# Expert stage issued by pairs of units, with the transposed tile read in place by TensorE

**Profile.** The page is one execution under the profiler, slowest core; times in us unless marked ns, Lnnn a source line. Parts: engine busy times, 40 slices in busy tenths (PEclk is TensorE's granted clock), DMA queues, the critical chain, the costliest instruction groups (busy, mean ns, idle before and its releaser), DMA issues.

```text
span 393.0 us, 8949 instructions
## 1 busy us (share of the span) xinstructions
PE 307.7 (78%) x2109; PEld 264.9 (67%) x2117; DVE 257.9 (66%) x1117; ACT 209.0 (53%) x670; POOL 223.9 (57%) x249
## 2 busy tenths in 40 slices
PE   7296987898875952220399999999999999999990
PEld 4164765776764842110288888988888888999990
DVE  4225979798797598669326666666666666666661
ACT  4245486665565440000166666666667767765550
POOL 5710320247765748877677305777777777744341
PEclk9759689879888568555559999999999999999997
DMA  7951203072111111111122101111211211110100
GB/s 210 309 133 33 75 0 108 2 191 80 39 47 37 36 36 46 50 58 51 44 61 59 31 3 38 56 53 60 59 51 58 60 54 51 57 42 28 36 29 20
DMA packets 26710, 24.46 MB, mean 62 GB/s; under 512 B 3987, under 2 KB 23587, under 8 KB 26662
## 3 DMA queue, kind: packets, MB, share of 16 engines
q0 software_dynamic: 6144, 13.32, 10.9%
q1 hardware_dynamic: 20518, 10.58, 10.1%
HBM read 15.14 MB, written 8.75 MB: 61 GB/s over the span
## 4 chain that ended last, share of the span: by engine, by line
PE 54%; POOL 20%; DVE 10%; issue 9%; DMA 2%; ACT 2%; POOLq 0%; DVEq 0%; ACTq 0%
PE at_ps L1263 22%; PE wh_ps L1244 18%; POOL sorted_rows L354 13%; PE at_ps L1261 5%; POOL rstd L363 4%; PE wh_ps L1125 2%; PE q_ps L1232 2%; DVE rows L634 2%; DVE bn L654 1%; DVE bn L662 1%; ACT wh L435 1%; POOL rows L384 1%; DVE lrelu L607 1%; PE q_ps L1113 1%; PE q_ps L1152 1%
## 5 line engine op out<-in xcount | busy, mean ns | idle before, releaser
L1263 PE MATMUL at_ps<-experts,hid 128*128 x620 | 106.8, 295 | 0.0
L1244 PE MATMUL wh_ps<-unit_x,unit_w 128*128 128x128 f32 x620 | 97.2, 281 | 0.5 <-DVE unit_x L1045 0.5
L541 ACT ACTIVATE hid<-wh_ps,unit_w 128x128 f32<-128x128 f32 x310 | 89.8, 369 | 14.1 <-PE wh_ps L1244 13.9
L390 POOL DMA_INDIRECT out_x<-rows x64 | 62.3, 973 | 53.4 <-DVE rows L1054 41.4
L1263 PEld LDWEIGHTS at_ps<-experts,hid 128*128 128x128 f32 x620 | 82.6, 194 | 4.0
L1244 PEld LDWEIGHTS wh_ps<-unit_x,unit_w 128*128 128x128 f32 x620 | 84.0, 197 | 1.0 <-DVE unit_x L1045 0.9
L354 POOL DMA_INDIRECT sorted_rows<-rows,pos x64 | 64.7, 1011 | 34.8 <-DVE pos L801 17.4
L1054 DVE SCALAR_TENSOR_TENSOR rows<-at_ps,rows 128x128 f32 x155 | 54.5, 351 | 45.6 <-PE at_ps L1263 25.6
L384 POOL DMA_INDIRECT rows<-sorted_rows,row_of x64 | 61.3, 957 | 20.8 <-issue 17.1
L1045 DVE COPY unit_x<-xnT 128x128 f32 x155 | 38.0, 245 | 25.4 <-issue 21.5
L1036 DVE COPY unit_w<-experts 128x258 f32 x155 | 46.9, 305 | 2.5 <-issue 2.5
(11 more groups left out here) (190 smaller groups left out, 426.3 us busy)
## 6 DMA issues: line engine op xcount, KB each, us to landing
xnT<-in_x SPq DMA_DIRECT2D x8, 512.0 KB, 4.4
adj_sb<-in_adj SPq DMA_DIRECT2D x8, 512.0 KB, 5.1
experts<-in_L_ffn_W SPq DMA_DIRECT2D x1, 1024.0 KB, 6.6
experts<-in_L_ffn_W SPq DMA_DIRECT2D x2, 512.0 KB, 8.1
sorted_rows<-rows,pos POOLq DMA_INDIRECT x64, 2.4
rows<-sorted_rows,row_of POOLq DMA_INDIRECT x64, 2.5
out_x<-rows POOLq DMA_INDIRECT x64
w_raw<-in_L_gnn_W SPq DMA_DIRECT2D x1, 64.0 KB, 3.2
```

The lines of the kernel that those rows point to most:

```text
L390: nc.gpsimd.indirect_dma_start(out=out_v, out_offset=bass.IndirectOffsetOnAxis(ap=rows[:, q + 1, TOK:TOK + 1].bitcast(I32), axis=0), in_=r ...
L541: last = nc.scalar.activation(hid[:, n % HR, c, :], wh_ps[:, n % 3, c * P:(c + 1) * P], ACT.Gelu, bias=unit_w[:, n % WR, B1 + c:B1 + c + 1])
L1244: last = nc.tensor.matmul(wh_ps[:, n % 3, c * P:(c + 1) * P], unit_w[:, n % WR, c * P:(c + 1) * P], unit_x[:, n % XS, :], start=True, stop ...
L1263: last = nc.tensor.matmul(at_ps[:, n % 3, 0:P], hid[:, n % HR, c, :], experts[:, bass.ds(e, 1), W2C + c * P:W2C + (c + 1) * P], start=Fals ...
```

**Timings so far.**

| what | before |
|---|---|
| time, median of 3 runs | 392.62 us (391.54 to 393.58) |
| the profiled execution: its own time, its span | 394.76 us, 393.0 us |
| busy PE (matmuls), PEld (weight loads) | 307.7 us (78%), 264.9 us (67%) |
| busy DVE (VectorE), ACT (ScalarE), POOL (GpSimd) | 257.9 us (66%), 209.0 us (53%), 223.9 us (57%) |
| PE busy and granted clock, 250 to 300 us | 49.59 of 50 us, 1.00 |
| DVE, ACT, POOL busy, 250 to 300 us | 33.05, 34.65, 38.10 us |

**Reference program.**

```python
x = x + gnn(layernorm(x), adj, W, a)                      # 64 graphs of 128 rows
xf = layernorm(x).reshape(-1, 128)
probs = softmax(xf @ gate_w + gate_b)
top2_vals, top2_idx = top_k(probs, 2)
cw = zeros((N, 8)).at[arange(N)[:, None], top2_idx].add(top2_vals)
out = 0
for e in range(8):                                         # b1, b2: biases of the two layers
    h = gelu(xf @ W1[e] + b1[e])                           # 128 -> 256
    out = out + cw[:, e:e + 1] * (h @ W2[e] + b2[e])       # 256 -> 128
x = x + out
```

**Modification.** The copy to `unit_x` is removed; `up` computes an address from the word and reads `xnT` at it. TensorE's order is now `turn`, `up` of units n+2 and n+3, the load of the word, `down` of units n and n+1. VectorE copies two units' weights, loads its word, then combines two units. The two units of a pair share a PSUM bank, and those who read it wait for the end of the pair. Rows are padded from 139 to 144 words, and field extraction gives a multiplied address. ScalarE's copy of a transposed tile comes behind the second gelu of a pair.

```diff
+ROW_STEP = 144
-XA = 4
-XS = 6
-        unit_x = sb("unit_x", [P, XS, P])
-        rows = sb("rows", [P, N_GRAPHS + 1, ROW])
+        rows = sb("rows", [P, N_GRAPHS + 1, ROW_STEP])
...
-        def tile_in(word, k):
-            return within((word >> (10 if k == 0 else 3)) & (TF - 1), NT)
+        def tile_times(word, k, size):
+            if k == 0:
+                return within((word & ((TF - 1) * FIELD)) // 64 * (size * 64 // FIELD), NT * size)
+            return within((word & ((TF - 1) * E)) * (size // E), NT * size)
+
+        def of_unit(ps, n, width):
+            return ps[:, n // 2 % 3, n % 2 * width:(n % 2 + 1) * width]
+
+        def pair_end(n):
+            return min(n // 2 * 2 + 2, NU)
...
             def gelu(n):
-                act.wait_ge(up_done, n + 1)
+                act.wait_ge(up_done, pair_end(n))
...
-                if n % 2 == 0:
+                if n % 2 == 1:
                     if n // 2 + 3 < NT:
                         copy_xnT(n // 2 + 3)
...
-            def copy_x(n, word):
-                tile = tile_in(word, n % 2)
-                dve.wait_ge(xnT_ready, min(n // 2 + 1, NT))
-                nc.vector.tensor_copy(unit_x[:, n % XS, :], xnT[:, bass.ds(tile, 1), :]).then_inc(unit_ready, 1)
...
             def combine(n, word):
-                tile = tile_in(word, n % 2)
+                at = tile_times(word, n % 2, ROW_STEP)
                 e = expert_in(word, n % 2)
-                dve.wait_ge(down_done, n + 1)
+                dve.wait_ge(down_done, pair_end(n))
                 if n >= 1:
                     dve.wait_ge(o_added, n)
-                o = rows[:, bass.ds(tile, 1), 0:P].rearrange("n o d -> n (o d)")
+                o = rows_flat[:, bass.ds(at, P)]
...
             for j in range((NU + 1) // 2):
                 n = 2 * j
-                if n + AHEAD < NU:
-                    copy_weights(n + AHEAD, expert_in(words[j + AHEAD // 2], 0))
-                if n + XA < NU:
-                    copy_x(n + XA, words[j + XA // 2])
-                combine(n, words[j])
-                if n + 1 + AHEAD < NU:
-                    copy_weights(n + 1 + AHEAD, expert_in(words[j + AHEAD // 2], 1))
+                for k in range(2):
+                    if n + k + AHEAD < NU:
+                        copy_weights(n + k + AHEAD, expert_in(words[j + AHEAD // 2], k))
                 if n + 2 + AHEAD < NU:
                     words.append(load_word(j + 1 + AHEAD // 2))
-                if n + 1 + XA < NU:
-                    copy_x(n + 1 + XA, words[j + XA // 2])
-                if n + 1 < NU:
-                    combine(n + 1, words[j])
+                for k in range(2):
+                    if n + k < NU:
+                        combine(n + k, words[j])
...
-            def up(n):
-                pe.wait_ge(unit_ready, unit_copies(n))
-                if n >= 3:
-                    pe.wait_ge(hid_ready, n - 2)
+            def up(n, word):
+                at = tile_times(word, n % 2, P)
+                pe.wait_ge(weights_ready, n + 1)
+                pe.wait_ge(xnT_ready, min(n // 2 + 1, NT))
+                if n >= 6:
+                    pe.wait_ge(hid_ready, pair_end(n - 6))
                 for c in range(HC):
-                    last = nc.tensor.matmul(wh_ps[:, n % 3, c * P:(c + 1) * P], unit_w[:, n % WR, c * P:(c + 1) * P],
-                                            unit_x[:, n % XS, :], start=True, stop=True)
+                    last = nc.tensor.matmul(of_unit(wh_ps, n, HC * P)[:, c * P:(c + 1) * P], unit_w[:, n % WR, c * P:(c + 1) * P],
+                                            xnT_flat[:, bass.ds(at, P)], start=True, stop=True)
...
-                if n >= 3:
-                    pe.wait_ge(o_added, n - 2)
+                if n >= 6:
+                    pe.wait_ge(o_added, pair_end(n - 6))
...
-                if n + 2 < NU:
-                    up(n + 2)
-                down(n, words[j])
-                if n + 3 < NU:
-                    up(n + 3)
+                for k in range(2, 4):
+                    if n + k < NU:
+                        up(n + k, words[j + 1])
                 if n + 4 < NU:
                     words.append(load_word(j + 2))
-                if n + 1 < NU:
-                    down(n + 1, words[j])
+                for k in range(2):
+                    if n + k < NU:
+                        down(n + k, words[j])
```

More of the change, by code:

```diff
@@ L234, in build @@
         xnT_ready = sem("xnT_ready")
-        unit_ready = sem("unit_ready")
+        weights_ready = sem("weights_ready")
         up_done = sem("up_done")
@@ L355, in sort_rows @@
                         out=sorted_rows, out_offset=bass.IndirectOffsetOnAxis(ap=pos[:, t:t + 1], axis=0),
-                        in_=rows[:, t + 1, :], in_offset=None).then_inc(rows_sorted, 16)
+                        in_=rows[:, t + 1, 0:ROW], in_offset=None).then_inc(rows_sorted, 16)
             def rstd_of(i):
@@ L384, in load_tile @@
                 nc.gpsimd.indirect_dma_start(
-                    out=rows[:, q + 1, :].bitcast(I32), out_offset=None, in_=sorted_rows.bitcast(I32),
+                    out=rows[:, q + 1, 0:ROW].bitcast(I32), out_offset=None, in_=sorted_rows.bitcast(I32),
                     in_offset=bass.IndirectOffsetOnAxis(ap=row_of[:, q:q + 1], axis=0)).then_inc(tile_loaded[q % XR], 16)
@@ L540, in gelu @@
                 for c in range(HC):
-                    last = nc.scalar.activation(hid[:, n % HR, c, :], wh_ps[:, n % 3, c * P:(c + 1) * P], ACT.Gelu,
+                    last = nc.scalar.activation(hid[:, n % HR, c, :], of_unit(wh_ps, n, HC * P)[:, c * P:(c + 1) * P], ACT.Gelu,
                                                 bias=unit_w[:, n % WR, B1 + c:B1 + c + 1])
@@ L1035, in copy_weights @@
             def copy_weights(n, e):
-                nc.vector.tensor_copy(unit_w[:, n % WR, :], experts[:, bass.ds(e, 1), 0:W2C]).then_inc(unit_ready, 1)
+                nc.vector.tensor_copy(unit_w[:, n % WR, :], experts[:, bass.ds(e, 1), 0:W2C]).then_inc(weights_ready, 1)
             def load_word(j):
@@ L1040, in load_word @@
                                       skip_runtime_bounds_check_because=BOUNDED)
-            def copy_x(n, word):
-                tile = tile_in(word, n % 2)
-                dve.wait_ge(xnT_ready, min(n // 2 + 1, NT))
-                nc.vector.tensor_copy(unit_x[:, n % XS, :], xnT[:, bass.ds(tile, 1), :]).then_inc(unit_ready, 1)
             def combine(n, word):
-                tile = tile_in(word, n % 2)
+                at = tile_times(word, n % 2, ROW_STEP)
                 e = expert_in(word, n % 2)
-                dve.wait_ge(down_done, n + 1)
+                dve.wait_ge(down_done, pair_end(n))
                 if n >= 1:
                     dve.wait_ge(o_added, n)
-                o = rows[:, bass.ds(tile, 1), 0:P].rearrange("n o d -> n (o d)")
-                nc.vector.scalar_tensor_tensor(out=o, in0=at_ps[:, n % 3, 0:P], scalar=rows_flat[:, bass.ds(tile * ROW + e + CW, 1)],
+                o = rows_flat[:, bass.ds(at, P)]
+                nc.vector.scalar_tensor_tensor(out=o, in0=of_unit(at_ps, n, P), scalar=rows_flat[:, bass.ds(at + e + CW, 1)],
                                                in1=o, op0=ALU.mult, op1=ALU.add).then_inc(o_added, 1)
@@ L1062, in _ @@
                 copy_weights(n, expert_in(words[n // 2], n % 2))
-            for n in range(XA):
-                copy_x(n, words[n // 2])
             for j in range((NU + 1) // 2):
                 n = 2 * j
-                if n + AHEAD < NU:
-                    copy_weights(n + AHEAD, expert_in(words[j + AHEAD // 2], 0))
-                if n + XA < NU:
-                    copy_x(n + XA, words[j + XA // 2])
-                combine(n, words[j])
-                if n + 1 + AHEAD < NU:
-                    copy_weights(n + 1 + AHEAD, expert_in(words[j + AHEAD // 2], 1))
+                for k in range(2):
+                    if n + k + AHEAD < NU:
+                        copy_weights(n + k + AHEAD, expert_in(words[j + AHEAD // 2], k))
                 if n + 2 + AHEAD < NU:
                     words.append(load_word(j + 1 + AHEAD // 2))
-                if n + 1 + XA < NU:
-                    copy_x(n + 1 + XA, words[j + XA // 2])
-                if n + 1 < NU:
-                    combine(n + 1, words[j])
+                for k in range(2):
+                    if n + k < NU:
+                        combine(n + k, words[j])
         @block.tensor
@@ L1226, in _ @@
             experts_bf = experts[:, :, :].bitcast(BF16)
+            xnT_flat = xnT[:, :, :].rearrange("n t w -> n (t w)")
             def turn(q):
@@ L1257, in down @@
                     pe.wait_ge(experts_loaded, 48)
-                if n >= 3:
-                    pe.wait_ge(o_added, n - 2)
+                if n >= 6:
+                    pe.wait_ge(o_added, pair_end(n - 6))
                 b2_rows = experts_bf[0:65, bass.ds(e, 1), 2 * B2C + 1:2 * WCOLS:2]
```

(8 more changed lines are left out.)

**Forecast.** TensorE was taken to set the pace from about 206 to 384 us. Two thirds of 0.29 us a pair, about 0.18 us, over some 75 pairs saves 13.5 us, less perhaps 0.5 us: 380 us, range 372 to 392 us.

**After the run.** Change in run time: +1.2%.

The changed kernel takes 397.83 us (median of 20 runs, 396.15 to 401.86); the kernel before, run beside it, takes 393.44 us (median of 20, 390.82 to 398.14). The ratio is 1.0122, with a 95% interval of 1.0091 to 1.0152: a little slower. The profiled execution's own time is 398.02 us, its span 396.1 us.

A forecast was written before the change was run, and what follows sets the result against it.

The forecast's parts named there:

- TensorE sets the pace: From about 206 to 384 us TensorE's matmuls follow one another; no other engine's idle time is on the chain.
- 0.29 us of every pair came from the load of the table's word: Second unit's second layer on TensorE: 0.29 us excess a pair, put down to a word load of about 0.9 us.
- about two thirds of it would come back: A second first layer before the load adds 0.45 us of cover, returning about 0.18 us a pair, 13.5 us in all.
- the address work: Two new address computations a pair in TensorE's queue, named as standing against the gain; some 0.1 us a pair if slower.
- its rival: TensorE's queue can't get further ahead, stall stays, address work adds 0.1 us a pair: about 400 us; slower given 0.08.
- VectorE might hold part of the gain: VectorE's two adds in a row show 0.40 us of dependence against 0.51 us of copies saved, close to the new pace.
- Waiting for whole pairs: Waits for both units of a pair, at the start and the end, cost perhaps 0.5 us.

**Why the prediction was wrong.**

It said 380 us (372 to 392) and faster; the kernel went from 393.44 to 397.83 us, 1.2% slower.

**That TensorE sets the pace** was right, but the step from there was incomplete: "TensorE" is its array and the queue that issues to it. The array needs 2.12 us for a pair of units with a transposition. The kernel before ran at 2.42 us because of a wait, the changed kernel at 2.43 us because of the queue.

**That 0.29 us of every pair came from the load of the table's word** was wrong in its cause; the size was right (2.42 less 2.12 us). It was read from the place: the load stood in front of the stall, in a queue that works in order. The stall was a wait for the second unit's gelu, which stood on ScalarE behind the copy of a transposed tile and the normalisation of the next one, and that copy waits for the transposition of the same pair. Moving only these two behind the second gelu in the kernel before, one line that the diff also has, gave 381.27 us against 395.38 us; moving only the load gave 402.95 us. The load holds the queue for about 0.3 us and not 0.9 us.

**That about two thirds of it would come back**, because a second first layer would cover the load, was wrong too. The stall went nearly whole (idle time in front of the biases fell from 8.2 us to 0.6 us in 100 us), and what removes it, as the run with that one line shows, is the move of copy and normalisation, which the prediction didn't price. The time was spent again in TensorE's queue.

**The main cause of the measured outcome** is the address work, which the prediction priced at nothing in its sum and at 0.1 us a pair in its rival. The in-place read adds two mask instructions and two address computations to a pair in TensorE's queue, 17 register instructions, waits and loads instead of 13. By their start times, each takes its 32 to 99 ns, the load 0.30 us, and another 0.07 us on average passes until the next one; together they fill the 2.43 us. The same count for the 13 of the kernel before gives some 1.9 us, an estimate, less than the 2.12 us of the array. So a queue that could have kept ahead of the array became the limit. With both addresses constant the kernel takes 378.54 us and a pair 2.12 us; with one of the two constant 382.99 us and 2.21 us; with a register for an address but no instructions to compute it, 378.81 us. The in-place read alone, put on the kernel whose copy and normalisation had been moved, raises it from 381.27 to 398.79 us. From the steps 2.43 and 2.21 us one unit's address costs some 0.22 us of the queue, an estimate.

**Why slower and not equal.** Pairs with a transposition take nearly the same time before and after. In the last 17 pairs, where no transposition delays the gelu, the kernel before had no stall to lose and ran at 2.15 us a pair; the changed one stays at 2.32 us, and from the last transposition to the last matmul it takes 3.2 us longer. The first ten steps from transposition to transposition give back 3.0 us and the other 53 cost 0.6 us; the stretch from the last matmul to the end is 1.0 us longer, with 0.48 to 0.53 us of idle time between the dependent combines instead of 0.40 us. That makes 1.8 us. The two profiled spans differ by 3.1 us, and 1.45 us of that lies before the first gather of the expert stage, at 191.55 us against 190.10 us; two kernels without padded rows, the one with the copy and normalisation moved and the one with the load moved, start theirs at 191.4 and 191.8 us, so that it is not put down to the change. The medians differ by 4.4 us: the sign and 1.8 us of it are explained, and the rest is open.

**That VectorE might hold part of the gain** did not happen: it waited for TensorE, and its two dependent combines fit at 2.12 us a pair as well. **Waiting for whole pairs**, priced at 0.5 us, costs nothing that can be seen in the middle of the stage: with it and constant addresses, TensorE is busy in all of the 50.00 us from 250 to 300 us. The rival that was named, a stall that stays because the queue can't get further ahead, plus 0.1 us a pair of address work, gave about 400 us. It came within 2.2 us of the time by luck: the stall didn't stay, and the address work takes 0.31 us a pair (2.43 less 2.12 us) from what the array allows.

**What to carry to other kernels.**

The queue that issues to an engine has a budget too: count the register instructions, semaphore waits and loads between an engine's matmuls, take their durations from the trace, add to each the gap that the trace shows (here 0.07 us on average), and compare with the time of the matmuls before moving address work to the engine that sets the pace. A stall that the profile calls "issue" can be a wait carried by a register instruction: look at which semaphores stand there, and at when the other engine's last write ended, before blaming what stands in front. When a change bundles several edits, time the cheapest one alone first: here one line was worth 3.5% (381.27 against 395.38 us), and another part of the same diff cost it all. Of the kernels measured here that still follow the table, the old one with this line alone is the fastest, 2.7 us above the one with both addresses constant.

**What the runs showed of the hardware.**

Matmuls of the first layer at an address in a register ran at the same rate as at a constant one (451 matmuls in 50 us each); only computing the address cost time. The queue's lead hides its rate at first. In the changed kernel the queue passed the wait that stands in front of a pair's transposition 1.18 us before that transposition started at 204.0 us, just after a stretch at half clock (granted clock 0.50, the level of 1.2 GHz, in 175 to 203 us); in the next four pairs the lead fell to 1.06, 0.96, 0.68 and 0.42 us, and later it was never above 0.39 us. Those first pairs took 2.12 us each, and the queue's 2.43 us showed only when the lead was used up. With both addresses constant the lead was 1.2 to 1.3 us in 250 to 300 us. A load of one word from on-chip memory into a register of TensorE's queue took 0.30 us (median of 21 in 250 to 300 us of the kernel before).
